# Cross-attention: the shares reach their keys' partitions through DRAM instead of through TensorE

### What is the reference?

```python
# 32 batches; x: 32 queries x 1024, context: 257 keys x 1024; 32 heads, 8 key heads of 32 columns
x = x + cross_attention(layernorm(x), context, context)    # the part that changes
#   q = xn @ Wq; k = context @ Wk; v = context @ Wv
#   scores = q @ k.T * 32 ** -0.5
#   probs = softmax(scores, axis=-1)                       # the shares
#   out = (probs @ v) @ Wo
y = layernorm(x)
x = x + eta * softmax(max(y @ y.T) - y @ y.T) @ y + y
x = x + mixture_of_8_experts(layernorm(x), top_k=2)
```

### Which lines change?

VectorE turns the shares of a half batch in 32x32 blocks (two instructions), right behind the multiplication that made them. The rows stay in groups of 32 partitions, so each block still has to move from the partitions of its query rows to those of its keys. One store of `blocks` writes 1 MB per batch to DRAM, 8 KB of each partition; when it has landed, four loads read it back, each to 32 partitions in pieces of 2 KB. SyncE issues all five, after the context loads of stage `b`, for batch `b - 2`; store and loads wait until the product with the values of the batch before is done. That product stands in step 5 instead of step 2. The last two batches are turned by TensorE as before. Four loads of output weights also wait until the last context is split, two of them have another place, and VectorE turns the context's first part and subtracts the last values in step 7 instead of step 6.

```diff
+def values_step(a):
+    return 5 if a < B - 2 else 2
...
-        pT = sh.at("pT", extra + 16 * KB, [P, NG // 2, 4 * P])
+        pT = sh.at("pT", extra + 16 * KB, [P, REP, NG, 2, SQ])
+        blocks = [sh.at("blocks0", extra + 24 * KB, [P, REP, NG, 2, SQ]), sh.at("blocks1", LOW0, [P, REP, NG, 2, SQ])]
...
+        MOVED = B - 2
...
+            def move_blocks(a):
+                sp.wait_ge(blocks_ready, 2 * a + 2)
+                if a >= 1:
+                    sp.wait_ge(pv_done, a)
+                sp.dma_start(p_dram[a % 2], blocks[a % 2][:, :, :, :, :].rearrange("p t h c q -> p (t h c q)")).then_inc(blocks_stored, 16)
+                sp.wait_ge(blocks_stored, 16 * a + 16)
+                for t in range(4):
+                    sp.dma_start(pT[t * 32:(t + 1) * 32, :, :, :, :].rearrange("p r h c q -> p r (h c q)"),
+                                 p_dram[a % 2, :, t * 2 * GT:(t + 1) * 2 * GT].rearrange("(r i) n -> i r n", i=32)).then_inc(blocks_moved[a % 2], 16)
...
                 if b == B - 1:
                     sp.wait_ge(v_done, B - 1)
+                    sp.wait_ge(cT_l_ready, 4 * B)
                     for c in range(EARLY_WO, KC - 1):
                         load_wo(c)
                 load_v_last(b)
                 load_context(b)
+                if 2 <= b:
+                    move_blocks(b - 2)
...
+            def turn_blocks(a, j):
+                if a >= 2:
+                    dve.wait_ge(blocks_moved[a % 2], 16 * 4 * (a // 2))
+                dve.wait_ge(prob_ready, 2 * a + j + 1)
+                for c in range(2):
+                    o = dve.transpose(blocks[a % 2][:, :, 4 * j:4 * j + 4, c, :].rearrange("p t h q -> p h t q"),
+                                      prob[:, 4 * j:4 * j + 4, c * P:(c + 1) * P].rearrange("p h (t i) -> p h t i", i=32))
+                o.then_inc(blocks_ready, 1)
...
+                    if heads and b - 1 < MOVED and s in (3, 6):
+                        turn_blocks(b - 1, s // 4)
...
             def times_values(a):
-                pe.wait_ge(turn_copied, PAIRS * (a + 1))
+                if a < MOVED:
+                    pe.wait_ge(blocks_moved[a % 2], 16 * 4 * (a // 2 + 1))
+                else:
+                    pe.wait_ge(turn_copied, PAIRS * (a - MOVED + 1))
...
-                    if s == 2 and rest:
+                    if rest and s == values_step(b - 2):
                         times_values(b - 2)
-                    if rest and s < 2:
+                    if rest and s < 2 and b - 2 >= MOVED:
                         turn_prob(b - 2, s + 2)
-                    if heads and s in (4, 6):
+                    if heads and s in (4, 6) and b - 1 >= MOVED:
                         turn_prob(b - 1, s // 2 - 2)
```

More of the change, by code:

```diff
@@ L174, in product_step, with attend @@
     return ((B - 1, 7), (B, 0), (B, 1), (B, 2), (B, 3), (B, 5), (B, 7), (B + 1, 1))[c]
-def attend(nc, sh, x, wq, wk, wv, wo, context, vlast_dram):
+def attend(nc, sh, x, wq, wk, wv, wo, context, vlast_dram, p_dram):
     with ExitStack() as ctx:
@@ L209, in attend @@
         kT = sb("kT", [P, 2, 2, SKP], F32)
-        wo_from = [LOW1 + 8 * D * (c + 1) + 4 * D for c in range(EARLY_WO)] + [LOW0, LOW0 + 4 * D, LOW0 + half, LOW0 + half + 4 * D, LOW1 + 4 * D]
+        wo_from = [LOW1 + 8 * D * (c + 1) + 4 * D for c in range(EARLY_WO)] + [extra + 41 * KB, extra + 45 * KB, LOW0 + half, LOW0 + half + 4 * D, LOW1 + 4 * D]
         wo_raw = [sh.at(f"wo_raw{c}", at, [P, D]) for c, at in enumerate(wo_from)]
@@ L249, in attend @@
         turned, turn_copied = sem("turned"), sem("turn_copied")
+        blocks_stored = sem("blocks_stored")
+        blocks_ready, blocks_moved = sem("blocks_ready"), [sem("blocks_moved0"), sem("blocks_moved1")]
         rsum_ready, prob_ready, pv_done, o_copied = sem("rsum_ready"), sem("prob_ready"), sh.pv_done, sh.o_copied
@@ L259, in copy_turned @@
         def copy_turned(eng, copy, a, pair):
[L260 to L263, removed]
+            eng.wait_ge(pv_done, a)
+            eng.wait_ge(turned, PAIRS * (a - MOVED) + pair + 1)
+            copy(pT[:, :, 2 * pair:2 * pair + 2, :, :].rearrange("p r i c q -> p i c r q"),
+                 turn_ps.rearrange("p (i c r q) -> p i c r q", i=2, c=2, q=SQ)).then_inc(turn_copied, 1)
         @block.sync
@@ L456, in _ @@
                         act.activation(kT[:, par, :, 0:2 * P], k_ps[:, :].rearrange("p (j n) -> p j n", j=2), ACT.Copy).then_inc(kT_ready, 1)
-                    if s == 3 and rest:
+                    if rest and s == values_step(b - 2) + 1:
                         act.wait_ge(pv_done, b - 1)
@@ L471, in _ @@
                     if (b, s) == (B + 1, 0):
+                        act.wait_ge(blocks_moved[1], 16 * 4 * (MOVED // 2))
                         act.wait_ge(s_done, 2 * (B - 1))
@@ L567, in _ @@
                         turn_context(b + 1, s // 2 + 1)
-                    if s == 6 and b + 2 < B:
-                        turn_context(b + 2, 0)
-                    if rest and s < 2:
+                    if rest and s < 2 and b - 2 >= MOVED:
                         copy_turned(dve, dve.tensor_copy, b - 2, s + 2)
@@ L573, in _ @@
                         normalize(b - 1, s // 4)
-                    if s == 6 and project:
+                    if heads and b - 1 < MOVED and s in (3, 6):
+                        turn_blocks(b - 1, s // 4)
+                    if s == 7 and b + 2 < B:
+                        turn_context(b + 2, 0)
+                    if s == 7 and project:
                         if b >= 2:
@@ L693, in turn_prob @@
                 pe.wait_ge(prob_ready, 2 * a + pair // 2 + 1)
-                if a > 0 or pair > 0:
-                    pe.wait_ge(turn_copied, PAIRS * a + pair)
+                if a > MOVED or pair > 0:
+                    pe.wait_ge(turn_copied, PAIRS * (a - MOVED) + pair)
                 for i in range(2):
@@ L711, in times_values @@
                             i = 4 * j + g
-                            o = pe.matmul(o_ps[g * DH:(g + 1) * DH, j * P:(j + 1) * P], v_sb[:, a % 2, c, slot_cols(i)], pT[:, i // 2, (i % 2 * 2 + c) * P:(i % 2 * 2 + c + 1) * P],
+                            o = pe.matmul(o_ps[g * DH:(g + 1) * DH, j * P:(j + 1) * P], v_sb[:, a % 2, c, slot_cols(i)], pT[:, :, i, c, :],
                                           start=(j == 0 and c == 0), stop=(j == 1 and c == 1), skip_group_check=True)
@@ L1671, in program @@
     vlast_dram = scratch("vlast_scratch", [B, KV], F32)
+    p_dram = scratch("p_scratch", [2, P, REP * 2 * GT], F32)
     n_dram = scratch("n_scratch", [B * SQ, D], F32)
@@ L1675, in program @@
         sh = Shared(nc, ctx)
-        attend(nc, sh, x, wq, wk, wv, wo, context, vlast_dram)
+        attend(nc, sh, x, wq, wk, wv, wo, context, vlast_dram, p_dram)
         finish(nc, sh, x, eta, gate, expert_w, out, n_dram, slot_dram)
```

### Where does the old version spend its time?

One profiled execution on the slowest core, in us unless ns is written; L12 is line 12 of the kernel. 1 busy time (PEld: TensorE's weight loads), 2 busy tenths in 40 slices (PEclk: granted clock), 3 DMA queues, 4 the chain that ended last, 5 costly groups with the idle time before them and its releaser, 6 DMA issues.

```text
span 1021.2 us, 22518 instructions
## 1 busy us (share of the span) xinstructions
PE 999.8 (98%) x8259; PEld 882.6 (86%) x8260; DVE 551.8 (54%) x962; ACT 450.4 (44%) x1064; POOL 309.4 (30%) x344
## 2 busy tenths in 40 slices
PE   8999999999999999999999999899998999999996
PEld 8999999999999999999999997677776788888885
DVE  7431165565565655555565566587888144444321
ACT  4321245554455554455554455332324354544421
POOL 2001333333333333333333320244453322222222
PEclk9999999999999999999999999899999999999999
DMA  9303424233242433424235211464448778687232
GB/s 309 108 2 85 97 49 94 62 80 86 56 94 48 94 70 72 92 50 94 56 87 161 63 67 64 122 177 91 118 144 212 243 244 239 196 265 233 51 74 40
DMA packets 70940, 117.05 MB, mean 115 GB/s; under 512 B 13312, under 2 KB 52416, under 8 KB 70848
## 3 DMA queue, kind: packets, MB, share of 16 engines
q1 hardware_dynamic: 63648, 98.96, 35.3%
q0 software_dynamic: 7200, 16.83, 7.8%
HBM read 102.00 MB, written 19.00 MB: 118 GB/s over the span
## 4 chain that ended last, share of the span: by engine, by line
PE 94%; DMA 2%; DVE 1%; issue 1%; POOL 1%; ACT 0%; SPq 0%; POOLq 0%; DVEq 0%; ACTq 0%
PE psum L643 19%; PE psum L1661 19%; PE psum L634 19%; PE psum L606 9%; PE psum L1499 8%; PE psum L698 6%; PE psum L687 4%; PE psum L712 3%; PE psum L1567 2%; PE psum L1576 2%; PE psum L671 1%; PE psum L1533 1%; DMA out_x<-x 1%; DMA xg<-n_scratch,idx 1%; PE psum L1511 1%
## 5 line engine op out<-in xcount | busy, mean ns | idle before, releaser
L347 POOL TENSOR_TENSOR cT_l<-cTr,cT_h 128x512 fp32r<-128x512 f32 x128 | 165.1, 1291 | 342.3 <-ACT cT_h L399 342.3
L450 ACT ACTIVATE psum<-psum,nmax 128x257 f32<-128x257 f32 x256 | 115.0, 449 | 94.5 <-DVE nmax L565 94.5
L634 PE MATMUL psum<-cT_h,wkv_h 128*128 128x256 f32 x512 | 155.1, 303 | 0.0
L643 PE MATMUL psum<-wkv_h,cT_h 128*128 128x256 f32 x512 | 153.6, 300 | 0.0
L643 PE MATMUL psum<-wkv_h,cT_l 128*128 128x256 f32 x512 | 145.0, 283 | 0.0
L643 PE MATMUL psum<-wkv_l,cT_h 128*128 128x256 f32 x512 | 145.0, 283 | 0.0
L634 PE MATMUL psum<-cT_h,wkv_l 128*128 128x256 f32 x512 | 144.9, 283 | 0.0
L634 PE MATMUL psum<-cT_l,wkv_h 128*128 128x256 f32 x512 | 144.7, 283 | 0.0
L565 DVE TENSOR_REDUCE nmax<-psum 128x4 f32<-128x1028 f32 x64 | 78.6, 1228 | 119.7 <-PE psum L687 119.7
L643 PEld LDWEIGHTS psum<-wkv_h,cT_h 128*128 128x128 f32 x512 | 97.9, 191 | 16.2 <-issue 16.2
L1661 PE MATMUL psum<-w_h,rows_h 128*128 x272 | 108.8, 400 | 0.0
(11 more groups left out here) (207 smaller groups left out, 2067.7 us busy)
## 6 DMA issues: line engine op xcount, KB each, us to landing
cx<-in_context SPq DMA_DIRECT2D x128, 256.0 KB, 4.8
raw<-in_expert_w SPq DMA_DIRECT2D x48, 512.0 KB, 7.3
x_in<-in_x SPq DMA_DIRECT2D x16, 512.0 KB, 7.4
expert_raw<-in_expert_w SPq DMA_DIRECT2D x16, 512.0 KB, 8.4
wq_raw<-in_wq SPq DMA_DIRECT2D x8, 512.0 KB, 8.5
v_last<-vlast_scratch SPq DMA_DIRECT2D x32, 128.0 KB, 3.5
wo_raw<-in_wo SPq DMA_DIRECT2D x8, 512.0 KB, 6.4
out_x<-x SPq DMA_DIRECT2D x8, 512.0 KB, 4.1
```

The source lines that it names most:

```text
L347: pool.tensor_tensor(rest, cTr[m % 2][:, :, :].rearrange("p a n -> p (a n)"), high.bitcast(F32), ALU.subtract).then_inc(cT_l_ready, 1)
L450: act.activation(s_ps[:, g, 0:SK], s_ps[:, g, 0:SK], ACT.Exp, bias=nmax[:, i:i + 1], accum_out=sums[:, i:i + 1]).then_inc(exp_done, 1)
L634: o = pe.matmul(k_ps[:, j * 256:(j + 1) * 256], wkv[w][:, k, j * P:(j + 1) * P], cT[t][b % 2][:, k, :], start=(j == 0 and k == 0 and n == ...
L643: o = pe.matmul(v_ps[:, a * KV:(a + 1) * KV], cT[t][b % 2][:, k, a * P:(a + 1) * P], wkv[w][:, k, KV:2 * KV], start=(a == 0 and k == 0 and ...
```

### What were the times without the change?

| What | Before |
|---|---|
| Median of 3 runs | 1022.48 us |
| Profiled execution, its time and its span | 1022.82 us, 1021.2 us |
| TensorE matmuls, busy | 999.8 us, 98% of the span, granted clock 0.993 |
| VectorE, ScalarE, GpSimd busy | 551.8, 450.4, 309.4 us |
| Share of TensorE in the chain that ended last | 94%, of it line 698 (transposes of the shares) 6% |
| 300 to 504 us: TensorE, VectorE, ScalarE busy of 204 us | 204.00, 120.50, 106.40 us |
| The same stretch: share of the 16 DMA engines, rate | 0.34, 76 GB/s |
| 400 to 417 us, about one batch: DMA share, rate | 0.36, 84 GB/s |
| DMA rate in the best of 40 slices (the first) | 309 GB/s |
| VectorE copy of four turned parts (line 263), median | 690 ns |
| ScalarE copy of the same size (line 263), median | 586 ns |
| VectorE transpose in 32x32 blocks of 128x512 (line 510), mean | 695 ns |

### What did the forecast say?

TensorE was taken to bound the attention stages: 1022.5 - 53 (transposes removed) + 12 (stalls in 30 batches) + 5 (last journey into output weights) = 987 us, 8 times in 10 within 968 to 1010 us.

### Faster or slower?

The kernel now needs 2.3% more time.

The kernel takes 1047.65 us, the median of 4 runs (1047.29 to 1053.59), against 1023.4 us for the kernel before beside it: a ratio of 1.0232, 95% interval 1.0209 to 1.0256. It is slower by 2.3%.

What follows compares the result with a forecast made beforehand.

Steps and rivals of the forecast that it cites:

- TensorE bounds the stages and the transposes cost 1.76 us each stage, 53 us in all: Attention stages: TensorE's chain holds 94% of the span; dropping four 0.44 us transpose groups in 30 batches saves 53 us.
- VectorE's extra work fits beside the softmax: Attention stages: VectorE swaps two copies (0.69 us) for four block transposes, about 11.2 of 14.4 us busy, which just fits.
- The deadline of 9.9 us: Attention: time from second shares turned to the product with the values, 14.4 + 2.8 - 7.3 = 9.9 us.
- The journey of 10.7 us: Shares through DRAM, in series: store 4.4 us, loads 4.8 us plus 1.5 us of issuing, 10.7 us.
- Half of the excess becomes waiting: TensorE's stall in attention: the 0.8 us too much costs about half per batch, 12 us in 30 batches.
- The output weights: End of attention: the last journey runs into 2 MB of output weights, an estimated 5 us more.
- The other side: Attention: queues take 16 us per journey, store waits for previous product, stage 17.2 us, kernel 1054 us; slower 0.09.

### Why was the prediction wrong?

Forecast were 987 us (968 to 1010) and faster with a chance of 0.88; measured were 1047.65 us, against 1023.4 us before. The main cause: the shares' way through DRAM, from the issue of the store to the product that reads them, took 13.36 us in the median of the 22 batches that waited, against a deadline of 9.9 us. So TensorE, whose time the change was to save, waited 55.3 us for it, and its clock fell at nine of the 20 waits between 150 and 600 us. With half of the bytes on that way, and all the work of softmax, turning and products as before, all but two late waits vanished, and a stage fell from 16.55 to 14.51 us in the mean of 28 (14.39 us where nothing waits).

**TensorE bounds the stages and the transposes cost 1.76 us each stage, 53 us in all: right.** Before the change a stage takes 16.16 us, and without the transposes and without waits 14.39 us: 1.77 us.

**VectorE's extra work fits beside the softmax: right.** The forecast put it at 11.2 of 14.4 us busy; the rows it used give 10.8 to 11.0. With half of the bytes VectorE did all its turning, 263.44 of 350 us busy, which is 10.8 us of a stage, and TensorE kept 14.39 us.

**The deadline of 9.9 us: right.** The second shares of a batch were said to be ready 7.3 us after the start of their scores. In the kernel after, in a batch whose scores started at 413.84 us, the blocks were ready at 421.21 us: 7.37 us. With half of the bytes, where TensorE doesn't wait, the product starts 9.97 us after the store.

**The journey of 10.7 us: wrong, and this is the step that failed.** It was summed from a store of 4.4 us (2.7 us of a 512 KB store of a later part of the kernel, plus 512 KB at the best rate that the page showed) and loads of 6.3 us (4.8 us, the median landing of one context load, plus 1.5 us for issuing four). The batch that had the queues to itself, with its store at 605.47 us, took 3.86 us for the store and 7.33 us for the loads, and its product started after 11.25 us: 1.3 us too late for the deadline with nothing beside it. The loads were put too low because the product waits for the last of four that are in flight together: there the first landed 3.8 us after its issue and the last 6.0 us. The kernel before showed this already: its four context loads took 7.38 us from the first issue to the last landing (median of 27 groups from 150 to 600 us). In all 30 batches the loads of the shares took 7.46 us in the median, 1.2 us more than forecast. The store took 5.6 us in the median, 1.2 us more than forecast and 1.7 us more than alone: it is mostly issued 4.75 us after the first of four context loads, and the last of these lands some 3 us after the store's issue. The Trainium skill, in "DMA: Bandwidth & Descriptors", section "Bandwidth", lists 6.15 us for 1 MB loaded from HBM by issues from GpSimd, and two such in series would be an estimated 12.3 us. The sum is near the trace's 11.25 us alone and 13.36 us beside other loads, the parts are not: SyncE's store took 3.86 us and its four loads 7.33 us.

**Half of the excess becomes waiting: roughly right as a rule.** (13.36 - 9.9) / 2 is 1.7 us per batch. In 28 batches, without the two behind loads of output weights, TensorE waited 41.6 us, 1.5 us per batch. The rule was fed 0.8 us of excess instead of 3.5.

**The clock: left out.** In 150 to 600 us TensorE's granted clock fell from 1.00 to 0.96. In 28 stages the matmuls need 28 x 14.39 = 402.9 us, the waits took 44.5 us of the 463.35 us, and 15.9 us are left for the lower clock, 0.6 us per stage. Filling the gaps with 464 useless transposes brought the clock back to 1.00 and the kernel from 1047.65 to 1040.11 us: a wait of TensorE cost more than as much work. The Trainium skill, in "TensorE: Matmul & The Clock Gate", section "HAM oscillation — how this bites in real kernels", tells of a kernel in which the wait for DMA slows the array again in every round. The trace agrees in part: a wait of 2.06 us was followed by a stage at 0.89, one of 2.91 us by a stage at 1.00.

**The output weights: half seen.** For the last journey, which runs into 2 MB of them, 5 us were forecast; TensorE waited 7.9 us for it, and issuing these 2 MB behind the journey instead of ahead saved 7.0 us. The other four weights, issued at 557 us, were not counted: the next store took 8.25 us (568.08 to 576.33), and its product waited 5.82 us.

**The other side.** The forecast gave slower a chance of 0.09 and named a way to it: the queues take 16 us per journey, the store waits for the product before, and the kernel takes 1054 us. The time came near that, but not by that way, so the nearness is luck. The journey came to 13.36 us, and in 24 of 30 batches the store left within 0.1 us of the end of the turning, not held by the product before. From the rows: -53 us of transposes, +55.3 us of waits, and an estimate of at most 26 us of lower clock (1046.0 x 0.032 less 1021.2 x 0.007 with the mean granted clocks 0.968 and 0.993) make +28 at most; the span grew by 24.8 us.

Two ways to mend it gave back less than expected. With the product two steps later the kernel took 1030.02 us, since the store waited for the product before and the whole way became one ring of about 16 us. With the store freed of that wait too it took 1029.42 us: the store left earlier, but took 7.7 us instead of 6.9 us. So in this order of issues an earlier start was paid back in a longer transfer. Whether the bytes, the pieces or the order on the queues make it so stays open. That the queues are simply full is not shown: 0.80 busy in a stage of 16.55 us is an estimated 13.2 us of work for them, less than the 14.39 us that a stage without waits would leave.

### What carries over to other kernels?

Work taken off a bound engine and sent through DRAM has a deadline, and the way there must be priced as its reader sees it. Of transfers in flight together count the last landing and not the median of one: four loads took 7.4 us where the median and the issuing gave 6.3 us. And price each with what shares the queues: the 1 MB store took 3.9 us alone, 5.6 us behind four context loads, and 10.7 us behind 2 MB of weights. Set the whole way (turning, store, landing, issue, loads) against the time to the first reader: here even the way without company was 1.3 us too long, and every stage paid. Before the whole is tuned, a run with half of the bytes tells at once whether the length of the way is what hurts.

### What did the hardware show beside this?

TensorE's waits and its clock are not in step: behind a wait of 2.06 us that ended at 400.96 us the products went to the lower clock 1.5 us later, while a longer wait, 2.91 us, that ended at 434.20 us, left the clock at 1.00. And 16 transposes of the identity ahead of each wait made the kernel 7.5 us faster than the waits alone, with the clock at 1.00 instead of 0.96 from 150 to 600 us.
